# Paired 16-bit marks, sign marks on ScalarE and split edge loads in a graph kernel's sort by source

## What was changed

The loads of the two columns move into the stage of the constants, and each column's transfer of its 127 full rows is split in one of 112 rows and one of 15. VectorE waits for each column by itself. In `permute` the block numbers and values are copied twice each in 16 bits; comparison and scaling read them as pairs, both on VectorE. Of the four step marks of a group VectorE makes two, as 2 from the edge's step on and 0 before it; ScalarE makes two, as signs (1 from the step on, -1 before). TensorE multiplies one more column, and differences of neighbouring columns, halved, give the row. `permute` with groups of one is as before, but for unused buffers.

```diff
+WHOLE = (P - 1) // 16 * 16
+
+def load_edges(sp, tile, dram, loaded):
+    for low, high in ((0, WHOLE), (WHOLE, P - 1)):
+        sp.dma_start(tile[low:high, :], dram[low * STEPS:high * STEPS].rearrange("(p t) -> p t", t=STEPS)).then_inc(loaded, 16)
+    sp.dma_start(tile[P - 1:P, 0:TAIL], dram[(P - 1) * STEPS:E].unsqueeze(0)).then_inc(loaded, 16)
 ...
-def constants(nc, env):
+def constants(nc, env, padded, loaded, loads):
 ...
+        @block.sync
+        def _(sp):
+            sp.wait_ge(padded, len(loads))
+            for (tile, dram), landed in zip(loads, loaded):
+                load_edges(sp, tile, dram, landed)
 ...
+            for tile, _ in loads:
+                nc.vector.memset(tile[:], ROWS - 1).then_inc(padded, 1)
             dve.wait_ge(filled, 9)
 ...
 def edge_columns:
-                for tile, dram in loads:
-                    sp.dma_start(tile[0:P - 1, :], dram[0:(P - 1) * STEPS].rearrange("(p t) -> p t", t=STEPS)).then_inc(loaded, 16)
-                    sp.dma_start(tile[P - 1:P, 0:TAIL], dram[(P - 1) * STEPS:E].unsqueeze(0)).then_inc(loaded, 16)
 ...
-                nc.vector.memset(node[:], ROWS - 1).then_inc(padded, 1)
-                nc.vector.memset(other[:], ROWS - 1).then_inc(padded, 1)
-                dve.wait_ge(loaded, 2 * len(loads) * 16)
+                dve.wait_ge(loaded[0], 3 * 16)
 ...
+                dve.wait_ge(loaded[1], 3 * 16)
                 then(nc.vector.tensor_scalar(out=env.piece[:], in0=other[:], scalar1=-OTHER_MIDDLE, scalar2=None, op0=ALU.add))
 ...
 def permute, VectorE:
-                        nc.vector.tensor_tensor(out=bulk(hot_block[:, h * group * P:(h + 1) * group * P], group),
-                                                in0=env.iota_p[:].unsqueeze(1).broadcast_to([P, group, P]),
-                                                in1=blk[:, span(g * group, group)].unsqueeze(2).broadcast_to([P, group, P]),
+                        nc.vector.tensor_tensor(out=rows_of_pairs(hot_block[:, h * group * P:(h + 1) * group * P], group),
+                                                in0=doubled(env.iota_p[:]).unsqueeze(1).broadcast_to([P, group, P // 2, 2]),
+                                                in1=doubled(blk_twice[:, 2 * g * group:2 * (g + 1) * group]).unsqueeze(2).broadcast_to([P, group, P // 2, 2]),
                                                 op=ALU.is_equal).then_inc(block_made, 1)
+                        dve.wait_ge(block_made, g + 1)
+                        nc.vector.tensor_tensor(out=rows_of_pairs(marked_piece[:, h * group * P:(h + 1) * group * P], group),
+                                                in0=rows_of_pairs(hot_block[:, h * group * P:(h + 1) * group * P], group),
+                                                in1=doubled(piece_twice[:, 2 * g * group:2 * (g + 1) * group]).unsqueeze(2).broadcast_to([P, group, P // 2, 2]),
+                                                op=ALU.mult).then_inc(marked, 1)
 ...
+                        elif u not in by_sign:
+                            last = nc.vector.tensor_scalar(out=hot_step[:, at:at + STEPS], in0=env.iota_steps[:],
+                                                           scalar1=stp[:, span(g * group + u, 1)], scalar2=2.0, op0=ALU.is_ge, op1=ALU.mult)
 ...
+                if by_act:
+                    nc.vector.tensor_scalar(out=half_past[:], in0=stp[:], scalar1=-1.0, scalar2=0.5, op0=ALU.mult, op1=ALU.add).then_inc(twice, 1)
 ...
+                    nc.vector.tensor_copy(doubled(blk_twice[:]), blk[:].unsqueeze(2).broadcast_to([P, tiles, 2])).then_inc(twice, 1)
+                    nc.vector.tensor_copy(doubled(piece_twice[:]), piece[:].unsqueeze(2).broadcast_to([P, tiles, 2])).then_inc(twice, 1)
+                    dve.wait_ge(twice, 5)
                 over_groups(dve, make)
+                if by_act:
+                    dve.wait_ge(used, tiles // group)
+                    nc.vector.tensor_copy(stepped[:], env.bank[0][:, 0:width]).then_inc(rowed, 1)
+                    dve.wait_ge(rowed, 1)
+                    nc.vector.tensor_tensor(out=sums[:, 0:1], in0=stepped[:, 0:1], in1=stepped[:, STEPS:], op=ALU.subtract).then_inc(rowed, 1)
+                    nc.vector.tensor_tensor(out=sums[:, 1:STEPS], in0=stepped[:, 1:STEPS], in1=stepped[:, 0:STEPS - 1], op=ALU.subtract).then_inc(rowed, 1)
 ...
 def permute, ScalarE:
-                def mark(g, h):
-                    act.wait_ge(block_made, g + 1)
-                    for u in range(group):
-                        v = h * group + u
-                        last = nc.scalar.activation(marked_piece[:, v * P:(v + 1) * P], hot_block[:, v * P:(v + 1) * P],
-                                                    ACT.Copy, scale=piece[:, span(g * group + u, 1)])
-                    last.then_inc(marked, 1)
+                def sign(g, h):
+                    if g >= RING:
+                        act.wait_ge(used, g - RING + 1)
+                    for u in by_sign:
+                        at = (h * group + u) * width
+                        last = nc.scalar.activation(hot_step[:, at:at + STEPS], env.iota_steps[:], ACT.Sign,
+                                                    bias=half_past[:, span(g * group + u, 1)])
+                    last.then_inc(signed, 1)
 ...
 def permute, TensorE:
+                        if by_act and u == by_sign[0]:
+                            pe.wait_ge(signed, g + 1)
                         last = nc.tensor.matmul(
-                            env.bank[0][:, 0:STEPS], marked_piece[:, v * P:(v + 1) * P], hot_step[:, v * STEPS:(v + 1) * STEPS],
+                            env.bank[0][:, 0:width], marked_piece[:, v * P:(v + 1) * P], hot_step[:, v * width:(v + 1) * width],
                             start=g == 0 and u == 0, stop=g == groups - 1 and u == group - 1)
```

More of the change, by code:

```diff
@@ L109, in later, with doubled, rows_of_pairs @@
     return not isinstance(g, int) or g >= 2
+def doubled(ap):
+    return ap.rearrange("p (a two) -> p a two", two=2)
+def rows_of_pairs(ap, rows):
+    return ap.rearrange("p (r a two) -> p r a two", r=rows, two=2)
 def bulk(ap, tiles=TILES):
     return ap.rearrange("p (a d) -> p a d", a=tiles)
-def constants(nc, env):
+WHOLE = (P - 1) // 16 * 16
[4 more added lines that the diff above has]
+def constants(nc, env, padded, loaded, loads):
     with ExitStack() as stack, phase(nc, "filled", "shaped", "grouped", "copied", "step", "turned") as \
@@ L182, in _, with edge_columns @@
                                          in1=env.code[:].unsqueeze(1).broadcast_to([P, GROUP, P]), op=ALU.mult))
-def edge_columns(nc, env, node_dram, other_dram):
+def edge_columns(nc, env, node, other, loaded):
     with ExitStack() as stack:
[L190 to L195, removed]
-                for tile, dram in loads:
-                    sp.dma_start(tile[0:P - 1, :], dram[0:(P - 1) * STEPS].rearrange("(p t) -> p t", t=STEPS)).then_inc(loaded, 16)
-                    sp.dma_start(tile[P - 1:P, 0:TAIL], dram[(P - 1) * STEPS:E].unsqueeze(0)).then_inc(loaded, 16)
+        part = buffer(stack, nc, "part", STEPS, I32)
+        with phase(nc, "step") as (step,), nc.Block() as block:
             @block.vector
@@ L252, in _ @@
                 for tile, dram, _ in columns:
-                    sp.dma_start(tile[0:P - 1, :], dram[0:(P - 1) * STEPS].rearrange("(p t) -> p t", t=STEPS)).then_inc(loaded, 16)
-                    sp.dma_start(tile[P - 1:P, 0:TAIL], dram[(P - 1) * STEPS:E].unsqueeze(0)).then_inc(loaded, 16)
-                sp.wait_ge(loaded, 32 * len(columns))
+                    load_edges(sp, tile, dram, loaded)
+                sp.wait_ge(loaded, 48 * len(columns))
             turn_bank = [env.bank[h][:].bitcast(BF16) for h in range(2)]
@@ L532, in node_ends, with permute @@
         segments(nc, env, order)
-def permute(nc, env, blk, stp, piece, tiles, group):
+def permute(nc, env, blk, stp, piece, tiles, group, sums=None):
     body = RING * group
@@ L552, in permute @@
     with ExitStack() as stack:
-        hot_step = buffer(stack, nc, "hot_step", body * STEPS, FP16)
+        width = STEPS + 1 if by_act else STEPS
+        by_sign = range(group // 2, group)
+        hot_step = buffer(stack, nc, "hot_step", body * width, FP16)
+        if by_act:
+            piece_twice, half_past = buffer(stack, nc, "piece_twice", 2 * tiles, FP16), buffer(stack, nc, "half_past", tiles)
+            stepped = buffer(stack, nc, "stepped", width)
         hot_block = buffer(stack, nc, "hot_block", body * P, FP16)
         marked_piece = buffer(stack, nc, "marked_piece", body * P, FP16)
-        with phase(nc, "block_made", "hot", "marked", "used") as (block_made, hot, marked, used), nc.Block() as block:
+        blk_twice = buffer(stack, nc, "blk_twice", 2 * tiles, FP16)
+        with phase(nc, "block_made", "hot", "marked", "used", "twice", "signed", "rowed") as \
+                (block_made, hot, marked, used, twice, signed, rowed), nc.Block() as block:
             @block.vector
```

(45 more changed lines are left out.)

## The program it belongs to

```python
def _L0_gnn_ref(x, src, dst, thetas, phis, gammas, betas):
    for l in range(thetas.shape[0]):
        xi = x[src]
        xj = x[dst]
        e = jax.nn.relu((xj - xi) @ thetas[l].T + xi @ phis[l].T)
        agg = jax.ops.segment_max(e, src, num_segments=N)
        ...
        x = jax.nn.relu((agg - mu) * jax.lax.rsqrt(var + BN_EPS) * gammas[l] + betas[l])
    return x
...
x = _layernorm(x + _L0_gnn_ref(x, src, dst, ...), axis=-1)
x = _layernorm(x + _L1_gnn_ref(x, edge_index, edge_type_16, edge_weight, ...), axis=-1)
x = _layernorm(x + _L2_gnn_ref(x, edge_index, ...), axis=-1)
x = _layernorm(x + _L3_gnn_ref(x, src, dst, ...), axis=-1)
```

## The kernel as it stood

| | |
|---|---|
| Time, median of 3 runs | 6119.08 us (6118.73 to 6134.15) |
| The profiled execution's own time | 6124.31 us |
| Span of the profiled execution | 6122.6 us |
| PE busy | 2810.2 us (46%) |
| VectorE (DVE) busy | 3702.7 us (60%) |
| ScalarE (ACT) busy | 1718.5 us (28%) |
| GpSimd (POOL) busy | 3225.7 us (53%) |
| Permutation by source | about 317 to 481 us of the span |

### Profiler output for the unedited kernel

The page is one execution under the profiler, slowest core; times in us unless marked ns, Lnnn a source line. Parts: engine busy times, 40 slices in busy tenths (PEclk is TensorE's granted clock), DMA queues, the critical chain, the costliest instruction groups (busy, mean ns, idle before and its releaser), DMA issues. The chain is left out here.

```text
span 6122.6 us, 50359 instructions
## 1 busy us (share of the span) xinstructions
PE 2810.2 (46%) x13323; PEld 1641.5 (27%) x13323; DVE 3702.7 (60%) x8897; ACT 1718.5 (28%) x4386; POOL 3225.7 (53%) x3188
## 2 busy tenths in 40 slices
PE   4553000654467676896000599000130007888858
PEld 3312000321243333343000244000120004666635
DVE  7995766587759886445663432433554336777862
ACT  2271000132227663211333221233320003333422
POOL 0003777477747775002777300777547774777740
PEclk9796555755578888898555799555565558999979
DMA  0003565365536554333666533566436553999930
GB/s 9 2 1 115 199 207 202 121 208 203 202 122 203 195 195 154 125 154 136 214 211 207 185 134 142 180 207 207 153 120 219 205 201 123 346 356 355 344 83 21
DMA packets 379888, 1066.21 MB, mean 174 GB/s; under 512 B 74258, under 2 KB 162612, under 8 KB 333012
## 3 DMA queue, kind: packets, MB, share of 16 engines
q1 hardware_dynamic: 213586, 595.68, 25.4%
q0 software_dynamic: 164688, 466.32, 24.8%
q10 hardware_dynamic: 1330, 0.99, 0.0%
HBM read 541.40 MB, written 521.29 MB: 174 GB/s over the span
## 5 line engine op out<-in xcount | busy, mean ns | idle before, releaser
L777 POOL DMA_INDIRECT out_of<-table,by_source_row x936 | 945.6, 1010 | 419.5 <-issue 257.2
L777 POOL DMA_INDIRECT rows<-typed_table,by_target_row x520 | 512.7, 986 | 535.9 <-PEq L761 377.8
L777 POOL DMA_INDIRECT y<-typed_table,by_target_row x312 | 320.0, 1026 | 535.8 <-PEq L761 441.0
L804 DVE SCALAR_TENSOR_TENSOR y<-y,by_source_anew,out_of 128x256 f32<-128x256 f32 x897 | 437.6, 488 | 185.9 <-DMA out_of<-table,by_source_row 156.6
L3051 POOL DMA_INDIRECT qv<-qv_table,by_target_row x416 | 453.7, 1091 | 161.2 <-issue 128.7
L777 POOL DMA_INDIRECT rows<-table,by_target_source x416 | 416.8, 1002 | 208.8 <-issue 112.5
L1438 PE MATMUL bank<-x,marks 128*128 128x416 f16 x1664 | 376.0, 395 | 171.3 <-DVE marks L1498 171.3
L1451 ACT ACTIVATE marks<-hot_block,x 128x128 f16<-128x128 f16 x1248 | 369.8, 386 | 189.3 <-DVE hot_block L1006 189.3
L777 POOL DMA_INDIRECT rows<-table,by_source_row x312 | 311.0, 997 | 95.1 <-issue 85.9
L2105 PE MATMUL bank<-weights,turned_y 128*128 128x512 f32 x800 | 356.7, 595 | 5.5 <-ACT turned_y L2165 5.5
L1912 PE MATMUL bank<-weights,out_of 128*128 128x512 f32 x800 | 350.1, 596 | 14.1 <-DVE weights L1957 14.1
(11 more groups left out here) (582 smaller groups left out, 7353.5 us busy)
## 6 DMA issues: line engine op xcount, KB each, us to landing
states<-y SPq DMA_DIRECT2D x156, 1024.0 KB, 4.6
typed_table<-staged SPq DMA_DIRECT2D x400, 256.0 KB, 2.0
states<-state SPq DMA_DIRECT2D x78, 1024.0 KB, 4.6
states<-out_of SPq DMA_DIRECT2D x78, 1024.0 KB, 4.3
wide_states<-y SPq DMA_DIRECT2D x52, 1088.0 KB
near<-k_rows SPq DMA_DIRECT2D x416, 128.0 KB
out_of<-table,by_source_row POOLq DMA_INDIRECT x936, 2.9
table<-out_of SPq DMA_DIRECT2D x75, 128.0 KB, 1.7
```

The lines of the kernel that those rows point to most:

```text
L777: pool.indirect_dma_start(out=rows[h][:, u * D:(u + 1) * D], out_offset=None, in_=table, in_offset=bass.IndirectOffsetOnAxis(ap=index_of[: ...
L804: nc.vector.scalar_tensor_tensor(out=state[h][:, u * D:(u + 1) * D], in0=before, scalar=marks[:, g * GROUP + u:g * GROUP + u + 1], in1=row ...
```

## Expected

Stages run one behind the other; VectorE waits for edge loads ahead of the sort and paces the permutation. Loads 20 us plus loop 28 us minus 4 us for passes around it gave 44 us, to 6075 us; range 6055 to 6093 us.

## Timing with the edit

The edit saved 0.68% of the run time.

| | before | after |
|---|---|---|
| Time, median | 6125.11 us (6118.73 to 6134.15, 4 runs) | 6085.25 us (6082.36 to 6090.29, 4 runs) |
| Span of the profiled execution | 6122.6 us | 6083.2 us |
| First pass over the edge columns starts at | 31.31 us | 10.98 us |
| First node mark behind the permutation starts at | 482.13 us | 433.36 us |

The node marks open the small permutation of the nodes that comes next. The ratio of the times is 0.9932, with a 95% interval of 0.9920 to 0.9944: 39.9 us less, 34 to 49 us by the interval. On another chip, against another set of runs of before, it was 0.9932 again (0.9915 to 0.9948).

A forecast was written before the change was run, and what follows sets the result against it.

The forecast's parts named there:

- The loads: Ahead of the sort: VectorE's whole 19.36 us wait for the second edge column goes, with the block change between: 20 us.
- the earlier start and the split: Edge loads: they start about 10 us earlier even if no faster, and the 112 rows divide evenly.
- The pace of the loop: Permutation: VectorE sets the pace, a group going from 1.55 to 1.28 us; 0.27 us x 104 = 28 us saved.
- pairs at the single rate: Permutation rival: comparison 0.69, product 0.60, group 1.81 us; loop loses 27 us, 6130 us in all; no own chance given.
- The passes around the loop: Permutation: doubled operands ahead of the loop and differences behind it cost about 4 us.
- the product on VectorE and the signs on ScalarE: Permutation group: product 0.34 us, overlapping the marks; two signs about 0.6 us each, 1.1 to 1.2 us, just below VectorE.
- all of a stage's saving reaches the end: Whole kernel: stages run one behind the other, so what a stage saves should reach the end; 44 us in sum.

## Afterwards

### Why the prediction was right, and where its steps were off

The measured 39.9 us have two main causes. VectorE paces the permutation, and its comparison, with all operands of 16 bits in pairs, takes 420 ns in place of 0.68 us; and the wait of 19.36 us for the edge columns is gone. The forecast was 44 us, 20 from the loads and 24 from the permutation. With the loads changed alone the kernel took 6112.53 us and with the permutation alone 6110.65 us, against 6133.72 us of before: 21.2 and 23.1 us.

- **The loads, 20 us forecast.** The first column pass starts 20.3 us earlier and the sort 19.9 us. The forecast named both reasons, the earlier start and the split. With the early start alone the sort began at 22.91 us, before it was 34.26 us, and with the split as well it is 14.32 us: taken in this order, 11.4 us of the gain are the start, 8.6 us the split. Without the split, loading ran at about 24 GB/s; with it, the transfers reached over ten times that in places, as the profiles' DMA lines show. The first is of the kernel with early loads left whole over 0 to 30 us (what follows from 24 us on are loads of the sort, split there), the second of the kernel after over 0 to 12 us, each in 40 slices of GB/s.

```profile
GB/s 0 0 0 7 4 27 22 24 24 24 27 24 24 24 22 24 24 27 24 27 24 24 27 24 24 27 24 10 0 0 0 0 11 16 235 97 224 206 150 204
```

```profile
GB/s 0 0 0 0 0 0 0 0 0 55 83 349 211 78 105 337 178 21 0 0 0 0 0 0 0 0 0 0 0 0 0 0 0 0 0 0 0 0 0 0
```

The Trainium skill, page "DMA: Bandwidth & Descriptors", section "Why a DMA increments its semaphore by 16 and not by 1", says that the number of DMA engines of a transfer is the largest up to 16 that divides its slowest dimension on both sides, so that 127 partitions go to one engine. The two lines agree with it, and so does the mean busy share of the core's 16 DMA engines: 0.07 from 4 to 20 us with the loads left whole, where one engine in 16 would be 0.06, and 0.53 from 2.5 to 5.5 us with them split.

- **The pace of the loop, 1.28 us forecast for a group (four of the 416 columns).** It is 1.27 us. The comparison was put at 0.42 us and took 420 ns; the two marks took 0.48 us as forecast, ScalarE's two signs 1.16 us (forecast 1.1 to 1.2 us), TensorE's four products 0.88 us. Kept in 32 bits with the same pairs, comparison and product took 682 and 692 ns and the stage was 55.9 us longer than in the kernel after, so the rival of the forecast, pairs at the single rate, has the price it was given: a group of 1.80 us, forecast 1.81 us. The Trainium skill, page "Vector Engine (DVE) Microarchitecture Reference", section "5.1 Performance modes — why throughput varies by op and dtype", lets two 16-bit values go together where every operand has 2 bytes and an innermost step of one; 420 against 682 ns agrees.

- **The passes around the loop, 4 us forecast.** These double the operands ahead of it and take the differences behind it. The loop gives 104 x (1.552 - 1.271) = 29.2 us, the whole stage 26.6 us; so they cost 2.6 us.

- **What the forecast gave credit for without need.** It summed the product on VectorE and the signs on ScalarE as parts of the new pace. With the loads early and, in the loop, only the comparison paired, a group took 1.29 us and the stage 149.9 us, against 1.27 and 150.0 us, and the kernel 6082.45 us against 6133.72 us of before on that chip. VectorE saves 0.47 us by handing over two marks and pays 0.45 us, 0.34 for the product and 0.11 for its wait on the comparison; ScalarE's work goes from 1.28 to 1.16 us a group. The trade comes out even.

- **The step that is not borne out: that all of a stage's saving reaches the end.** The trace has the permutation done 48.8 us earlier, more than the 44 us forecast: 19.9 us by the sort's start, 2.2 us by a shorter sort, which the forecast did not name and which lies within the sort's spread of 3 us (whether its own loads, now split too, shorten it is not shown), and 26.6 us by the permutation. But the medians differ by 39.9 us and on another chip by 41.5 us. So the 39.9 us lie near the 44 us in part by luck: the stages saved 4.8 us more than forecast, and about 9 us of it did not reach the end. The part from the first node mark (VectorE's first pass of the small permutation that comes next) to the end has the same instructions in all kernels, and took 5640.5 us in the one trace of before and 5646.0 to 5658.6 us in seven traces of changed kernels; the kernel after alone had 5649.8 and 5658.6 us. Its first 1240 us agree to 3 us and its last 290 us to 2 us in all eight traces, so the differences arise between. One place where they arise is the block change behind the attention pass, read as VectorE's wait there in the views of waits of before, after, the kernel with the loads alone, and the kernel with pairs in 32 bits, in this order:

```profile
DVE found L3483 <- PEq L83: 11.4, 1, 11.4
```

```profile
DVE found L3533 <- PEq L83: 17.2, 1, 17.2
```

```profile
DVE found L3499 <- PEq L83: 17.8, 1, 17.8
```

```profile
DVE found L3533 <- PEq L83: 10.6, 1, 10.6
```

The wait is long with the old permutation and short with the new one as well as the other way round, and with the old loads and the new permutation it was 17.3 us, so it is no price of either edit. That accounts for 5.8 us of the 9.3 us between the traces of before and after. Not every kernel falls short: with the loads early and only the comparison paired, the first node mark came 50.1 us earlier and the time was 51.3 us less (43 to 63 us by the interval). Whether the layers behind give back some microseconds on average in the kernel after, and why, is open: it came out about 8 to 9 us short twice, but both intervals, 34 to 49 us and about 32 to 52 us, hold 44 us and reach 48.8 us.

### What to carry to other kernels

Where a two-operand VectorE pass with a broadcast operand paces a loop, copy that operand twice in 16 bits and read it in pairs (in 16 bits without pairs it was not run); here this one edit gave the whole gain of the loop (1.29 us a group alone, 1.27 us with the rest). After such an edit, look at the loop again before moving work between engines: VectorE and ScalarE at 1.29 and 1.28 us a group had nothing left to trade. Start loads in the stage ahead of their use (11.4 us here), and give them a row count that divides over the DMA engines (8.6 us here, by 112 and 15 rows in place of 127).

### What the runs showed of the hardware

A load of 127 rows of 1664 bytes moved at about 24 GB/s. With two of them left whole, the small transfer issued behind the second held its issuing queue for 8.45 us, and the first pass of the next block began 0.97 us after that, 3.4 us later than with the loads split. ScalarE's signs of 416 columns kept it busy 0.58 us each (120.9 us for 208), though one lasts 634 ns, so such passes overlap.
